# A graph layer's node phase: 32 columns move from one projection to another

### What does this kernel compute?

```
xn = layernorm(x)                                  # no weight, no bias
feat_src = (xn @ W_n).reshape(N, 8, 32)            # table, gathered by the edges' sources
el = einsum('nhd,hdt->nht', feat_src, attn_l)      # 32 columns, gathered with the table
er = einsum('nhd,hdt->nht', feat_src, attn_r)      # 32 columns, read by the edges' destinations
q, k, v = split(xn @ Wqkv, 3)                      # linear attention over all nodes ("mix")
```

### Which lines change?

The 32 columns of er leave `wcat`'s matmul (320 to 288 columns) and join the second group of the q, k, v projection (256 to 288). The raw er weights are copied once from `wcat` to the end of `wqkv`. The scaling into `er_f` moves from the first loop of ScalarE to the second, and the semaphore counts follow.

```diff
-        wqkv = sb("wqkv", [P, KD, 3 * D])
+        wqkv = sb("wqkv", [P, KD, 3 * D + HT])
...
-                pool.wait_ge(trow_ok, t * 2 + 1)
+                pool.wait_ge(trow_ok, t + 1)
...
+            act.wait_ge(attn_wc, KD)
+            act.copy(wqkv[:, :, 3 * D:3 * D + HT], wcat[:, :, ROW:ROW + HT]).then_inc(attn_wc, 1)
...
                 act.mul(trow[:, t % XR, :], ps_row[t % 4][:, 0:ROW], rstd_x[:, t:t + 1]).then_inc(trow_ok, 1)
-                act.mul(er_f[:, t, :], ps_row[t % 4][:, ROW:ROW + HT], rstd_x[:, t:t + 1]).then_inc(trow_ok, 1)
...
                 act.mul(vtile[:, row_of(t), 0:D].rearrange("p a n -> p (a n)"), ps_v[s][:, 0:D],
                         rstd_x[:, row_of(t)]).then_inc(kept, 1)
+                act.mul(flat(er_f, t), ps_v[s][:, D:ROW], rstd_x[:, row_of(t)]).then_inc(kept, 1)
...
-                dve.wait_ge(kept, t * 3 + 2)
+                dve.wait_ge(kept, t * 4 + 2)
...
                 if t >= 4:
 
-                    pe.wait_ge(trow_ok, (t - 3) * 2)
+                    pe.wait_ge(trow_ok, t - 3)
                 for k in range(KD):
-                    last = pe.matmul(ps_row[t % 4][:, 0:D + 2 * HT], part(xq, t, k), wcat[:, k, :],
+                    last = pe.matmul(ps_row[t % 4][:, 0:ROW], part(xq, t, k), wcat[:, k, 0:ROW],
                                      start=(k == 0), stop=(k == KD - 1))
...
-                    pe.wait_ge(kept, (t - 1) * 3)
+                    pe.wait_ge(kept, (t - 1) * 4)
...
                 for k in range(KD):
-                    last = pe.matmul(ps_v[s][:, 0:D], part(xq, t, k), wqkv[:, k, 2 * D:3 * D],
+                    last = pe.matmul(ps_v[s][:, 0:ROW], part(xq, t, k), wqkv[:, k, 2 * D:3 * D + HT],
                                      start=(k == 0), stop=(k == KD - 1))
```

More of the change, by code:

```diff
@@ L320, in _ @@
             load_x(2)
-            sp.dma_start(wqkv[:, :, :], io["Wqkv"].rearrange("(c p) n -> p c n", p=P)).then_inc(late_in, 16)
+            sp.dma_start(wqkv[:, :, 0:3 * D], io["Wqkv"].rearrange("(c p) n -> p c n", p=P)).then_inc(late_in, 16)
             load_xT(3)
@@ L500, in center_weights @@
                 for k in range(KD):
-                    dve.tensor_tensor(wcat[:, k, :], wcat[:, k, :], ps_qk[1][:, 0:D + 2 * HT],
+                    dve.tensor_tensor(wcat[:, k, 0:ROW], wcat[:, k, 0:ROW], ps_qk[1][:, 0:ROW],
                                       ALU.subtract).then_inc(centered, 1)
@@ L510, in center_v @@
                 dve.wait_ge(mean_ps, 3)
-                dve.tensor_tensor(wqkv[:, k, 2 * D:3 * D], wqkv[:, k, 2 * D:3 * D], ps_v[0][:, 0:D],
+                dve.tensor_tensor(wqkv[:, k, 2 * D:3 * D + HT], wqkv[:, k, 2 * D:3 * D + HT], ps_v[0][:, 0:ROW],
                                   ALU.subtract).then_inc(centered, 1)
@@ L588, in _ @@
             dve.memset(ctx_sb[:, :, :], 0.0).then_inc(ctx_c, 1)
-            dve.wait_ge(trow_ok, 2 * NT)
+            dve.wait_ge(kept, 4 * NT)
             for i in range(XB):
@@ L677, in _ @@
             for k in range(KD):
-                last = pe.matmul(ps_qk[1][:, 0:D + 2 * HT], cen[:, :], wcat[:, k, :], start=(k == 0), stop=(k == KD - 1))
+                last = pe.matmul(ps_qk[1][:, 0:ROW], cen[:, :], wcat[:, k, 0:ROW], start=(k == 0), stop=(k == KD - 1))
             last.then_inc(mean_ps, 1)
@@ L704, in mean_late @@
                 pe.wait_ge(late_in, 16 * 4)
+                pe.wait_ge(attn_wc, KD + 1)
                 for k in range(KD):
@@ L707, in mean_late @@
                 for k in range(KD):
-                    last = pe.matmul(ps_v[0][:, 0:D], cen[:, :], wqkv[:, k, 2 * D:3 * D],
+                    last = pe.matmul(ps_v[0][:, 0:ROW], cen[:, :], wqkv[:, k, 2 * D:3 * D + HT],
                                      start=(k == 0), stop=(k == KD - 1))
@@ L716, in project_qkv @@
                 if later(t):
-                    pe.wait_ge(kept, (t - 1) * 3)
+                    pe.wait_ge(kept, (t - 1) * 4)
                 elif t == 1:
-                    pe.wait_ge(trow_ok, 2 * NT)
+                    pe.wait_ge(trow_ok, NT)
                 settle(pe)
@@ L729, in _ @@
             tiles(pe, (project_qkv, 0), unrolled=True)
-            pe.wait_ge(kept, 3 * NT)
-            pe.wait_ge(trow_ok, 2 * NT)
+            pe.wait_ge(kept, 4 * NT)
             pe.wait_ge(kmax_ok, NT)
```

### What does the profiler show before the change?

How to read it: one execution, slowest core, us unless ns; L and a number is a source line. 1 busy time by engine, 2 the same in 40 slices (tenths; PEclk the granted TensorE clock), 3 DMA queues, 4 the chain that set the end, 5 groups by cost and what they waited for, 6 DMA issues and landing times. The chain is left out here.

```text
span 3135.7 us, 74963 instructions
## 1 busy us (share of the span) xinstructions
PE 2859.0 (91%) x21350; PEld 2369.6 (76%) x21351; DVE 2637.6 (84%) x4799; ACT 1698.2 (54%) x5754; POOL 1613.8 (51%) x1725
## 2 busy tenths in 40 slices
PE   8997599998999999899999999997599999999999
PEld 6565377777777777677777777776488888888899
DVE  5676699998999999899999999997687777777776
ACT  6552256665666666566666666665443333333343
POOL 3777677777777777777777777775000000000000
PEclk9998899999999999999999999998799999999999
DMA  8678876776777767667676777774210000000000
GB/s 316 216 254 301 308 203 201 201 210 197 208 213 201 210 199 210 196 203 210 200 210 200 212 213 204 205 204 131 83 59 22 21 22 21 22 21 18 18 23 11
DMA packets 275932, 500.29 MB, mean 160 GB/s; under 512 B 80679, under 2 KB 177474, under 8 KB 269008
## 3 DMA queue, kind: packets, MB, share of 16 engines
q0 software_dynamic: 85456, 282.69, 31.3%
q1 hardware_dynamic: 190336, 215.88, 21.7%
HBM read 410.81 MB, written 87.57 MB: 159 GB/s over the span
## 5 line engine op out<-in xcount | busy, mean ns | idle before, releaser
L945 POOL DMA_INDIRECT gat<-scratch_table,idx x1360 | 1307.3, 961 | 420.1 <-issue 411.4
L1297 PE MATMUL ps_s<-msg,oh 128*128 128x272 f32 x4000 | 1021.1, 404 | 106.0 <-ACT tmp L1010 56.3
L1297 PEld LDWEIGHTS ps_s<-msg,oh 128*128 128x128 f32 x4000 | 738.5, 192 | 251.7 <-ACT tmp L1010 108.6
L1019 ACT ACTIVATE acc<-acc,sc 128x33 f32<-128x33 f32 x2000 | 458.8, 340 | 224.2 <-DVE acc L1133 222.5
L1582 ACT ACTIVATE h<-ps_h,fsh,fsc 128x512 f32<-128x512 f32 (+1 forms) x416 | 290.8, 750 | 508.5 <-PE ps_h L1796 508.5
L1145 DVE TENSOR_TENSOR msg<-gat,ps_m 128x2048 f32<-128x2048 f32 x250 | 559.6, 2279 | 0.0
L1535 POOL DMA_DIRECT2D out<-y x13 | 9.8, 757 | 896.9 <-DVE y L1750 896.9
L1010 ACT ACTIVATE tmp<-ps_s,sc 128x33 f32<-128x33 f32 x2000 | 384.4, 304 | 17.2
L999 ACT CAST oh<-ps_o 128x1024 f32<-128x1024 bf16 x250 | 259.1, 1037 | 139.6 <-PE ps_o L1236 136.7
L1625 DVE CAST h_hi<-h 128x1024 fp32r<-128x1024 f32 (+1 forms) x208 | 137.3, 660 | 201.4 <-ACT h L1582 201.3
L1158 DVE TENSOR_TENSOR_SCAN runm<-penr,ps_e 16x1024 f32<-16x1024 bf16 x125 | 284.3, 2275 | 12.8
(11 more groups left out here) (222 smaller groups left out, 5158.8 us busy)
## 6 DMA issues: line engine op xcount, KB each, us to landing
d16r<-scratch_dst SPq DMA_DIRECT2D x250, 256.0 KB
scratch_acc<-acc SPq DMA_DIRECT2D x250, 136.0 KB
scratch_ahead<-stage SPq DMA_DIRECT2D x26, 1152.0 KB, 5.1
gat<-scratch_ahead POOLq DMA_DIRECT2D x26, 1152.0 KB
edge<-in_edge SPq DMA_DIRECT2D x250, 88.0 KB
gat<-scratch_table,idx POOLq DMA_INDIRECT x1360
scratch_table<-stage POOLq DMA_DIRECT2D x49, 144.0 KB, 5.3
xq<-in_xT SPq DMA_DIRECT2D x7, 896.0 KB, 9.9
```

Source lines behind the costliest of these rows:

```text
L945: pool.indirect_dma_start(out=gat[:, s, c, :], out_offset=None, in_=scr["table_rows"], in_offset=bass.IndirectOffsetOnAxis(ap=rows[:, at:a ...
L1019: act.mul(acc[:, new, cols], acc[:, old, cols], sc[:, j, 0, h:h + 1]).then_inc(scaled, 1)
L1297: last = pe.matmul(ps_s[j][:, 0:SUMS], oh[:, s, j, c, :], msg[:, 2 * (s % 2) + j, c, :], start=(c == 0), stop=(c == C - 1), skip_group_che ...
```

### How fast was the old version?

| what | us |
|---|---|
| median of three runs | 3138.56 |
| the three runs | 3139.44, 3132.06, 3138.56 |
| span of the profiled execution (its own time is not listed apart from the runs) | 3135.7 |
| TensorE busy (PE) | 2859.0 (91%) |
| VectorE busy (DVE) | 2637.6 (84%) |
| ScalarE busy (ACT) | 1698.2 (54%) |
| GpSimd busy (POOL) | 1613.8 (51%) |

### Did it help?

About level: a run takes 0.16% more time than it did.

The changed kernel takes 3143.12 us (median of 20 runs, 3138.13 to 3147.03); the kernel before, run beside it, 3138.69 us (20 runs, 3132.06 to 3141.78). The ratio is 1.0016, with a 95% interval of 1.0009 to 1.0023: slower by about 4.4 us between the medians. (The ratio is not the quotient of the two medians, which is 1.0014.)

What follows compares the result with a forecast made beforehand. The prediction took TensorE to bound its two stages but gathers, waiting for stores, to set the pace downstream; -5.3 + 5.3 on TensorE and 0 to -1 at the gathers gave about -0.5 us of 3138.56: 3138 us, between 3131 and 3143.

Steps and rivals of the forecast that it cites:

- TensorE's price: In both projections a matmul column costs 0.84 ns, so 32 columns come to 27 ns, with four matmuls a tile.
- the two stages: Over 49 tiles the table's projection loses 5.3 us and the q, k, v projection gains 5.3 us on TensorE.
- the gathers wait for the table's stores: At the table's end, GpSimd's gathers wait for backlogged stores; a projection ending 5 us earlier brings 0 to 1 us.
- the mix's stall of 10.95 us: The mix stalls until 279.34 us behind a gathered group's store, absorbing small q, k, v shifts and passing on gather gains.
- the sum: Over the node phase, -5.3 + 5.3 on TensorE and 0 to -1 at the gathers: about -0.5 us of 3138.56.
- the forecast of -0.5 us: For the whole kernel, about 0.5 us gained of 3138.56, predicted as 3138 us; within 0.3% given chance 0.90.
- The slower way: In q, k, v, ScalarE's fourth operation holds up TensorE's double buffer 19 us; the stall leaves about 8 us, 3147 us.
- the faster way: At the table's end, stores follow TensorE after all, so the whole 5 us passes through the gathers: 3133 us.

### Why the kernel became slower, and what the prediction missed

The change made the kernel slower by 4.4 us (3138.69 to 3143.12 us, ratio 1.0016, interval 1.0009 to 1.0023). The main cause: GpSimd's gathers run in step with the tiles of the q, k, v projection, two to a tile, and the moved columns make each tile 0.11 us longer. A gather takes 0.945 us and a pause of 0.30 us when nothing holds it; one that starts while VectorE runs a tensor_tensor on two SBUF tensors took up to 1.14 us in these two kernels. By 200 us that puts the gathers back by 5.1 us (91 gathers, 56 ns each). Of this, about 1.2 us came from the gathers falling in step earlier (at 84.37 us and not at 104.84; no run tells why), the rest from the longer tile. The mix waits for a store that stands behind a gathered group in SyncE's order, so its stall ends 5.1 us later and the node phase 4.9 us later. With the wider q, k, v matmul alone added to the kernel before, the ratio was 1.0016 as well (3142.2 us); with the columns taken out of the changed kernel's matmul and all else left, 0.9996 (3135.8 us); with VectorE's two operations reading one input from PSUM, 0.9993 for the changed kernel and 0.9994 for the one before (3136.22 and 3136.69 us).

Point by point:

- TensorE's price was right: 32 columns at 27 ns, four times a tile. A 288-column matmul measured 406 ns, between 379 and 433. But the two stages did not cancel, and TensorE did not leave the second one when it did before: the q, k, v projection took 5.2 us longer, the table's projection ended only 3.0 us earlier, and TensorE left q, k, v 2.2 us later (198.5 for 196.3). This miss cost nothing, because the mix's stall lies behind it: with the two VectorE operations reading PSUM, the changed kernel left q, k, v at 199.9 us, and the node phase's last store came 0.7 us earlier than in the kernel before.
- The prediction said that the gathers wait for the table's stores and not for TensorE, so that an earlier projection brings them 0 to 1 us. That held: ScalarE finished the table 3.0 us earlier, and the first gather started 0.24 us earlier.
- It said that the mix's stall of 10.95 us takes up small shifts of q, k, v and hands on whatever the gathers gain. That held too: VectorE entered the stall 2.1 us later and left it 5.1 us later. What the stall handed on was a loss.
- The step that failed is the sum: "-5.3 + 5.3 on TensorE, 0 to -1 at the gathers". It priced the gathers by their start alone, and let them run at a pace of their own from there. Once they are in step with the tile they have none. The time given to q, k, v lay beside the gathers and stretched them; the time taken from the table lay where the stores hid it. In place of 0 to -1 us at the gathers, the runs show -0.2 us at their start and +5.1 us on their way. With these the forecast of -0.5 us would have been near 3143.5 us. The measured time lies just above the range of 3131 to 3143; that the change stayed within 0.3% is due to the size of the loss and not to the mechanism that was forecast.
- The slower way that it named, ScalarE's fourth operation holding up TensorE's buffers (3147 us), did not happen: with that operation kept and only the columns taken out, the kernel took 3135.8 us. Nor did the faster way, the stores following TensorE.
- The trace of before had the sign: from 104.84 us on, every second gather of the q, k, v stage took 1.02 us and not 0.95, and two gathers with their pauses made 2.57 us, within 0.02 us of a tile. Here a duration that alternated in step with another engine's loop was a wait that the profile books as busy time; the column of idle time said only "issue".

The Trainium skill, page "SBUF — State Buffer", section "Who interferes with whom", says that a VectorE instruction with two SBUF inputs contends with a GpSimd instruction that reads SBUF, and that one with at most one SBUF input (outside the 2-port modes) does not. This case agrees: 1.00 to 1.16 us for a gather that starts with 0.18 us or more of such an operation still to run, 0.94 to 0.95 us once each operation has one SBUF input (but for the first two gathers, 1.04 and 0.98 us in every kernel). Another section of that page, "SBUF: two separate sides", says that whichever starts first gets the pair of ports that the two engines share for the whole instruction. For the gathers the traces show less: a running maximum that began 0.23 us into a gather of 0.95 us took its usual 0.43 us, and a subtraction that began 0.04 us into a gather took 0.42 us. The measurement decides.

Each of the two operations does it by itself. In the kernel before, the gather of 82.11 us started with 0.30 us of the subtraction left and took 1.12 us; in the changed kernel, the gather of 84.37 us started with 0.29 us of the running maximum left and took 1.11 us. What stays open is what each is worth in the time of the kernel, as no run left only one of them with two SBUF inputs, and what decides when the gathers fall in step.

### What carries over to other kernels?

Before work is moved from one stage to another, look at what runs beside each of them on the other engines, not only at the engine that does the work: equal TensorE time is not equal when a paced engine lies beside one stage and slack beside the other. Where durations on one engine alternate, add up a period and compare it with the loops of the others; equal periods pointed to a hidden wait here. Where GpSimd's gathers are on the path, a VectorE tensor_tensor with one operand in PSUM left them alone here.

### What did the runs show of the hardware that was not expected?

A gather that starts while VectorE runs a 0.43 us tensor_tensor on two SBUF tensors ends up to 0.21 us late (1.16 us for 0.945, in the changed kernel with the columns taken out), and such delays lock a stream of gathers to VectorE's loop: 8 gathers in 10.32 us beside a tile of 2.58 us, 10.74 beside one of 2.69, 10.0 without the lock. The delay is what is left of VectorE's operation when the gather starts, less about 0.13 us (0.115 to 0.145 in the timelines of the four kernels with two SBUF inputs, up to 200 us); with 0.14 us or less left there was none to speak of (0.94 to 0.96 us), and an operation that started after the gather, even by 0.04 us, delayed nothing. Faster gathers are partly given back: unlocked, the group ahead of the mix came at 269.45 us in the changed kernel and 268.46 us in the one before, where it had been at 269.75 us before, as GpSimd then waited 5.8 and 2.9 us for its buffers to be stored.
